# Softmax division moved from the attention weights to the loaded context, and a four-tile adjacency buffer for the first head

### What does this kernel compute?

```python
q, k, v = (split_heads(x @ w + b) for w, b in ...)        # 16 x 8 x 512 x 48
scores = einsum('bhqd,bhkd->bhqk', q, k) * 48 ** -0.5 + adj[:, None]
attn = softmax(scores, axis=-1)
ctx = einsum('bhij,bhjd->bhid', attn, v)
x1 = rmsnorm(x + ctx @ wo + bo) * alpha1 + gamma1
y = rmsnorm(x1 + silu(x1 @ w1 + b1) @ w2 + b2) * alpha2 + gamma2
out = layernorm(x + y)
```

### What does the change do?

The logits are now negated (their minimum is the negated maximum, and the exponential takes scale -1), the weights stay unnormalised, and the sixteen columns between a head's high and low values are ones instead of zeros, so that the product with the values also yields each query's sum, sixteen times. The context is stored as seven groups of 16 rows per head, loaded with one DMA, its sums inverted on VectorE (128x512), its parts added and then multiplied on GpSimd. The value bias is added after that, in the split. wo's rows are permuted to suit. The adjacency buffer of the first head holds all four query tiles. The program is built with a DMA scratch of 1024.

```diff
-        self.ctx_a = sb("ctx_a", [P, KT, N])
-        self.ctx_b = sb("ctx_b", [P, KT, N])
+        self.ctx_raw = sb("ctx_raw", [P, CTX_PARTS, N])
+        self.inv_sum = sb("inv_sum", [P, N])
...
+    def invert_sums(self, nc, dve, b):
+        dve.wait_ge(self.ctx_loaded, DMA * (b + 1))
+
+        wait_past(dve, self.ctx_divided, KT * b)
+        nc.vector.reciprocal(self.inv_sum[:, :], self.ctx_raw[:, KT, :]).then_inc(self.sum_inverted, 1)
+
+    def divide_context(self, pool, b):
+        pool.wait_ge(self.ctx_loaded, DMA * (b + 1))
         for k in range(KT):
-            pool.tensor_tensor(self.ctx_a[:, k, :], self.ctx_a[:, k, :], self.ctx_b[:, k, :], ALU.add)\
-                .then_inc(self.ctx_summed, 1)
+            pool.tensor_tensor(self.ctx_raw[:, k, :], self.ctx_raw[:, k, :], self.ctx_raw[:, KT + 1 + k, :], ALU.add)\
+                .then_inc(self.ctx_added, 1)
+        pool.wait_ge(self.sum_inverted, b + 1)
+        for k in range(KT):
+            pool.wait_ge(self.ctx_added, KT * b + k + 1)
+            pool.tensor_tensor(self.ctx_raw[:, k, :], self.ctx_raw[:, k, :], self.inv_sum[:, :], ALU.mult)\
+                .then_inc(self.ctx_divided, 1)
...
-        adj_first = sb("adj_first", [P, 2, N])
+        adj_first = sb("adj_first", [P, TT, N])
...
-                for part, row in enumerate((0, LO)):
-                    sp.dma_start(ctx_dram[b, part, h * DH:(h + 1) * DH, :],
-                                 ctx_stage[row:row + DH, h % 2, :]).then_inc(ctx_stored[h % 2], DMA)
+                sp.dma_start(ctx_dram[b, h * ROWS:(h + 1) * ROWS, :, :].rearrange("r k n -> k r n"),
+                             ctx_stage[0:V_COLS, h % 2, :]).then_inc(ctx_stored[h % 2], DMA)
...
-                        wait_apart(sp, logits_ready, score_no(b, 0, 1), zeroed)
-                        load_adj(adj_first[:, :, :], b + 1, 0, adj_first_loaded)
+                        wait_apart(sp, logits_ready, score_no(b, 0, TT - 1), consts_loaded)
+                        load_adj_first(b + 1)
...
-            def normalise(b, h, pair):
-
-                at = ring(h, 2 * pair + 1)
-                wait_apart(pool, inv_done, pair_no(b, h, pair), consts_ready)
-                pool.tensor_scalar(probs[:, at, :], probs[:, at, :], inv_sum[:, at:at + 1], None,
-                                   ALU.mult).then_inc(probs_ready[1], 1)
-
             def batch(b, last=False):
                 for p in range(PAIRS):
-                    for pair in pairs_of(b, p + AHEAD - 1):
-                        normalise(*pair)
                     if p in XT_AT and not last:
                         xT_low(b + 1, p - XT_AT[0])
                     if p == 6 and last:
-                        shared.sum_context(pool, 0)
-
-            pool.memset(bv_c[:, :], 0.0).then_inc(zeroed, 1)
-            pool.memset(v_s[:, :, :, DH:LO].bitcast(FP32), 0.0).then_inc(consts_ready, 1)
+                        shared.divide_context(pool, 0)
+
+            pool.memset(v_s[:, :, :, DH:LO].bitcast(FP32), 1.0).then_inc(consts_ready, 1)
...
-                act.wait_ge(neg_max_ready, pair_no(b, h, qt // 2))
-                nc.scalar.activation(probs[:, at, :], probs[:, at, :], ACT.Exp,
-                                     bias=neg_max[:, at:at + 1], accum_out=row_sum[:, at:at + 1])\
-                  .then_inc(exp_done, 1)
+                wait_apart(act, logits_ready, score_no(b, h, qt), consts_ready)
+                nc.scalar.activation(probs[:, at, :], probs[:, at, :], ACT.Exp, scale=-1.0,
+                                     bias=neg_max[:, at:at + 1]).then_inc(exp_done, 1)
...
-                nc.scalar.activation(ctx_stage[0:V_COLS, h % 2, :], ps_g[bank][0:V_COLS, :], ACT.Identity,
-                                     bias=bv_c[0:V_COLS, h:h + 1]).then_inc(ctx_staged, 1)
+                nc.scalar.activation(ctx_stage[0:V_COLS, h % 2, :], ps_g[bank][0:V_COLS, :], ACT.Copy)\
+                  .then_inc(ctx_staged, 1)
...
-                    rows = adj_first[:, qt, :] if h == 0 and pair == 0 else adj_s[:, qt, :]
+                    rows = adj_first[:, qt, :] if h == 0 else adj_s[:, qt, :]
...
                     nc.vector.tensor_tensor_reduce(out=probs[:, at, :], in0=ps_s[qt % 2][:, :],
-                                                   in1=rows, scale=1.0, scalar=-BIG,
-                                                   op0=ALU.add, op1=ALU.max,
-                                                   accum_out=row_max[:, at:at + 1]).then_inc(logits_ready, 1)
...
+                                                   in1=rows, scale=-1.0, scalar=BIG,
+                                                   op0=ALU.add, op1=ALU.min,
+                                                   accum_out=neg_max[:, at:at + 1]).then_inc(logits_ready, 1)
...
                     pT_low(b, p // 2, p % 2)
-                    for pair in pairs_of(b, p + AHEAD - 1):
-                        normalise(*pair)
+                    if p == 6 and last:
+                        shared.invert_sums(nc, dve, 0)
...
-                for i in range(2):
-                    pe.wait_ge(probs_ready[i], pair_no(b, h, pair))
+                pe.wait_ge(exp_done, score_no(b, h, 2 * pair + 1))
...
+            sp.dma_start(bv_c[:, :], bvT).then_inc(bv_loaded, DMA)
             load_x1_rows(0)
...
-                nc.scalar.activation(ctx_hi[:, k, :], ctx_a[:, k, :], ACT.Copy).then_inc(ctx_hi_done, 1)
+                nc.scalar.activation(ctx_hi[:, k, :], ctx_raw[:, k, :], ACT.Identity,
+                                     bias=bv_c[:, k:k + 1]).then_inc(ctx_hi_done, 1)
...
+                    if first and j == 1:
+                        shared.invert_sums(nc, dve, 1)
...
+                    if t == 0 and two_more:
+                        shared.invert_sums(nc, dve, b + 2)
...
-    nc = _bacc.Bacc("TRN2", target_bir_lowering=False, num_devices=1)
+    nc = _bacc.Bacc("TRN2", target_bir_lowering=False, num_devices=1, dynamic_dma_scratch_size=1024)
```

More of the change, by code:

```diff
@@ L54 @@
 V_COLS = LO + DH
+ROWS = 16
+assert H * ROWS == P and DH == KT * ROWS and LO == DH + ROWS
+CTX_PARTS = V_COLS // ROWS
 STACK_DMAS = [2 * len(heads_of_tile(t)) for t in range(KT)]
@@ L152, in __init__, with attention_phase @@
         self.wo_lo = sb("wo_lo", [P, KT, D], FP32R)
-        self.ctx_a = sb("ctx_a", [P, KT, N])
-        self.ctx_b = sb("ctx_b", [P, KT, N])
+        self.ctx_raw = sb("ctx_raw", [P, CTX_PARTS, N])
+        self.inv_sum = sb("inv_sum", [P, N])
         self.ctx_loaded = stack.enter_context(nc.semaphore("ctx_loaded"))
-        self.ctx_summed = stack.enter_context(nc.semaphore("ctx_summed"))
+        self.sum_inverted = stack.enter_context(nc.semaphore("sum_inverted"))
+        self.ctx_added = stack.enter_context(nc.semaphore("ctx_added"))
+        self.ctx_divided = stack.enter_context(nc.semaphore("ctx_divided"))
     def load_context(self, sp, ctx_dram, b):
[L159 to L164, removed]
-        for k in range(KT):
-            pool.tensor_tensor(self.ctx_a[:, k, :], self.ctx_a[:, k, :], self.ctx_b[:, k, :], ALU.add)\
-                .then_inc(self.ctx_summed, 1)
-def attention_phase(nc, shared, xT, adj, wq, bqT, wk, bkT, wv, bv, wo, ctx_dram):
+        sp.dma_start(self.ctx_raw[:, :, :], ctx_dram[b]).then_inc(self.ctx_loaded, DMA)
+    def invert_sums(self, nc, dve, b):
[4 more added lines that the diff above has]
+        pool.wait_ge(self.ctx_loaded, DMA * (b + 1))
+        for k in range(KT):
+            pool.tensor_tensor(self.ctx_raw[:, k, :], self.ctx_raw[:, k, :], self.ctx_raw[:, KT + 1 + k, :], ALU.add)\
[5 more added lines that the diff above has]
+                .then_inc(self.ctx_divided, 1)
+def attention_phase(nc, shared, xT, adj, wq, bqT, wk, bkT, wv, wo, ctx_dram):
     ctx = ExitStack()
@@ L216, in attention_phase @@
         adj_loaded = [sem(f"adj_loaded{i}") for i in range(2)]
-        adj_first_loaded = sem("adj_first_loaded")
-        zeroed = sem("zeroed")
+        adj_first_loaded = [sem(f"adj_first_loaded{i}") for i in range(2)]
         consts_ready = sem("consts_ready")
@@ L232, in attention_phase @@
         logits_ready = sem("logits_ready")
-        neg_max_ready = sem("neg_max_ready")
         exp_done = sem("exp_done")
-        inv_done = sem("inv_done")
-        probs_ready = [sem(f"probs_ready{i}") for i in range(2)]
         transposed = sem("transposed")
@@ L246, in attention_phase @@
         wo_split = sem("wo_split")
-        wo_raw = shared.ctx_a[:, :, 0:D]
+        wo_raw = shared.ctx_raw[:, 0:KT, 0:D]
         def score_no(b, h, qt):
@@ L283, in load_adj, with load_adj_first @@
                 sp.dma_start(tile, rows.rearrange("(t p) k -> p t k", p=P)).then_inc(loaded, DMA)
+            def load_adj_first(b):
+                for pair in range(2):
+                    load_adj(adj_first[:, 2 * pair:2 * pair + 2, :], b, pair, adj_first_loaded[pair])
             def load_adj_pair(b, pair):
```

(75 more changed lines are left out.)

26 lines of the change are left out of this document (1 added, 25 removed).

### Where does the old version spend its time?

How to read it: one execution, slowest core, us unless ns; L and a number is a source line. 1 busy time by engine, 2 the same in 40 slices (tenths; PEclk the granted TensorE clock), 3 DMA queues, 4 the chain that set the end, 5 groups by cost and what they waited for, 6 DMA issues and landing times. The chain is left out here.

```text
span 2011.0 us, 37267 instructions
## 1 busy us (share of the span) xinstructions
PE 1950.1 (97%) x10336; PEld 1695.2 (84%) x10336; DVE 1454.2 (72%) x3022; ACT 1231.2 (61%) x2408; POOL 1007.0 (50%) x1005
## 2 busy tenths in 40 slices
PE   7999999999999999999986999999999999999998
PEld 5788888888888888888875899999999999999997
DVE  6898888988998889988985555555655555655644
ACT  4888788877888788877874344344433343444432
POOL 3444444443444434444444566555565666555643
PEclk9999999999999999999997999999999999999999
DMA  7444554445444554445424222222211122222011
GB/s 211 122 131 127 147 151 122 114 133 164 122 131 124 143 161 114 126 126 161 130 73 153 88 74 74 78 78 78 78 47 44 70 74 78 78 78 78 16 40 40
DMA packets 114581, 210.12 MB, mean 104 GB/s; under 512 B 18160, under 2 KB 46576, under 8 KB 114544
## 3 DMA queue, kind: packets, MB, share of 16 engines
q1 hardware_dynamic: 114544, 209.67, 35.6%
HBM read 96.35 MB, written 37.75 MB: 67 GB/s over the span
## 5 line engine op out<-in xcount | busy, mean ns | idle before, releaser
L379 POOL TENSOR_SCALAR probs<-probs,inv_sum 128x512 f32<-128x512 f32 x256 | 402.1, 1571 | 504.0 <-DVE inv_sum L552 502.4
L447 ACT ACTIVATE probs<-probs,neg_max 128x512 f32<-128x512 f32 x512 | 364.6, 715 | 75.3 <-DVE neg_max L546 74.8
L538 DVE CUSTOM_DVE_ANT_0 probs<-ps_s,adj_s 128x512 f32<-128x512 f32 x480 | 309.4, 681 | 40.3 <-DMA adj_s<-in_adj 37.2
L564 DVE TENSOR_TENSOR pT_lo<-ps_t,pT_hi 128x1024 fp32r<-128x1024 f32 x256 | 312.0, 1219 | 28.2 <-ACT pT_hi L455 27.5
L455 ACT ACTIVATE pT_hi<-ps_t 128x1024 fp32r<-128x1024 f32 x256 | 261.3, 1021 | 85.3 <-PE ps_t L688 83.3
L1156 DVE TENSOR_TENSOR h_lo<-hidden,h_hi 128x512 fp32r<-128x512 f32 x192 | 166.6, 868 | 175.4 <-ACT h_hi L1062 174.9
L688 PEld LDWEIGHTS ps_t<-ident,probs 128*128 128x128 f32 x2048 | 239.4, 140 | 36.2 <-DVE probs L558 2.4
L688 PE MATMUL ps_t<-ident,probs 128*128 128x128 f32 x2048 | 265.9, 273 | 1.5 <-DVE probs L558 1.5
L1271 PE MATMUL ps_y<-w_hi,h_hi 128*128 128x384 f32 x768 | 257.9, 336 | 0.0
L1271 PE MATMUL ps_y<-w_hi,h_lo 128*128 128x384 f32 x768 | 256.6, 334 | 0.0
L1271 PE MATMUL ps_y<-w_lo,h_hi 128*128 128x384 f32 x768 | 256.6, 334 | 0.0
(11 more groups left out here) (104 smaller groups left out, 4131.4 us busy)
## 6 DMA issues: line engine op xcount, KB each, us to landing
q_both<-stage_q SPq DMA_DIRECT2D x192, 192.0 KB, 3.7
ctx_dram<-ctx_stage SPq DMA_DIRECT2D x256, 96.0 KB, 2.0
k_hl<-stage_k SPq DMA_DIRECT2D x192, 96.0 KB, 2.4
adj_s<-in_adj SPq DMA_DIRECT2D x32, 512.0 KB, 3.7
xT_raw<-in_xT SPq DMA_DIRECT2D x16, 768.0 KB, 4.7
ctx_a<-ctx_dram SPq DMA_DIRECT2D x16, 768.0 KB, 4.6
ctx_b<-ctx_dram SPq DMA_DIRECT2D x16, 768.0 KB, 6.1
x<-in_x SPq DMA_DIRECT2D x16, 768.0 KB, 5.8
```

Of the source, the lines that this page charges most:

```text
L379: pool.tensor_scalar(probs[:, at, :], probs[:, at, :], inv_sum[:, at:at + 1], None, ALU.mult).then_inc(probs_ready[1], 1)
L447: nc.scalar.activation(probs[:, at, :], probs[:, at, :], ACT.Exp, bias=neg_max[:, at:at + 1], accum_out=row_sum[:, at:at + 1])\
L538: nc.vector.tensor_tensor_reduce(out=probs[:, at, :], in0=ps_s[qt % 2][:, :], in1=rows, scale=1.0, scalar=-BIG, op0=ALU.add, op1=ALU.max, ...
L564: nc.vector.tensor_tensor(pT_lo[:, h % 2, s, :, :].rearrange("p q k i -> p (q k i)"), ps_t[pair][:, :, :].rearrange("p q n -> p (q n)"), p ...
```

### How long did it take before?

| | |
|---|---|
| time, median of 3 | 2014.05 us (2013.85 to 2014.87) |
| the profiled execution | 2012.8 us, span 2011.0 us |
| TensorE busy | 1950.1 us, 97% |
| VectorE busy | 1454.2 us, 72% |
| ScalarE busy | 1231.2 us, 61% |
| GpSimd busy | 1007.0 us, 50% |
| GpSimd scaling of the weights | 402.1 us, 1571 ns each, x256 |
| VectorE scaling of the weights | 155.8 us, 609 ns each, x256 |
| end of attention, start of the second phase | about 1056 and 1059 us |

### Faster or slower?

The edit saved 1.4% of the run time.

The changed kernel takes 1987.66 us (1986.12 to 1989.46, four runs) beside 2014.46 us for the kernel before; the ratio is 0.9864 with a 95% interval from 0.9847 to 0.9881. The gain of about 27 us is more than twice the forecast 10.5 us.

What follows compares the result with a forecast made beforehand. TensorE was taken to bound both halves, with only its idle time to win. 2014.05 - 9 (middle of attention) - 2.5 (prologue and last batch) + 1 (seam) = about 2003.5 us, range 1997.5 to 2009.5.

Steps and rivals of the forecast that it cites:

- The step that failed: TensorE, attention and feed-forward: only its idle time can be won; its weight loads' 33.6 us of waits largely overlap matmuls.
- 2.5 us more from the first and the last batch: Prologue and last attention batch: 2 to 3 us won; 3.2 us at the latter's end are the same wait.
- Adjacency term: Middle of attention: the logits' 37.2 us wait for the adjacency goes, VectorE's work shrinks; 9 us of some 13 idle.
- The scaling taken off VectorE and GpSimd: Attention: 402.1 us on GpSimd and 155.8 us on VectorE removed, mostly off the path, running two pairs ahead of the transposes.
- about 1 us was charged for the seam: Seam: context split waits for a bias load, x rows' constants queue behind, a reciprocal enters VectorE's backlog; 1 us cost.
- the 0.7 to 4 us taken: VectorE: one added 128x512 reciprocal per batch, without a row in the profile, assumed to take 0.7 to 4 us.
- the reciprocals and multiplications hide: Feed-forward loop: the added reciprocal and three GpSimd multiplications per batch hide, with VectorE busy 56% and GpSimd 58%.
- The strongest way to the slower side: Attention: smaller DMA scratch or one-piece store lengthens transfers by 1 us per batch; with reciprocal stalls about 2022 us; slower 0.05.

### Why the direction was right and the size wrong

**The main cause is the adjacency buffer.** With the four-tile buffer alone (and the DMA scratch of 1024, which no run separates from it) the kernel took 1990.51 us, 0.9866 of the time before; with the whole change 0.9864. VectorE's logits for the second half of head 0 had waited for adj_s, 37.2 us in 14 waits, and that held the score banks and TensorE. The trace shows why the load was late: it was issued at 538.68 us, behind eight copies of q that took the queue from 531.13 us on, and VectorE got it at 542.99 us. The last logits that read the old rows had ended at 533.80 us, so the buffer stood free for 4.9 us, and for 4.6 to 5.3 us in the other batches. Reading both halves of head 0 from a buffer filled in the batch before takes that load off the path. Issuing the load ahead of the copies was not tried; it might have won part of the same time without a larger buffer.

**The step that failed: TensorE's idle time was taken as all that can be won.** The prediction saw 8.8 us of waits on TensorE and 33.6 us on its weight loads, held that the latter largely overlap matmuls, and took 9 us of some 13 idle us, with 2.5 us more from the first and the last batch. In fact attention became 31.6 us shorter. A matmul of 512 columns is recorded as some 390 ns long, but in flow the next starts 230 ns after it, so a matmul may start up to 160 ns late (an estimate, 390 less 230) and the profile shows no idle time. The kernel before shows it (start, length):

```profile
508.12 0.39 PE L701 MATMUL ps_g<-pT_hi,v_s 128*112 128x512 f32 x1
508.35 0.40 PE L701 MATMUL ps_g<-pT_lo,v_s 128*112 128x512 f32 x1
508.76 0.50 PE L676 MATMUL ps_s<-k_hl,q_both 96*128 96x512 f32 x1
509.10 0.40 PE L678 MATMUL ps_s<-k_hl,q_both 96*128 96x512 f32 x1
509.37 0.50 PE L676 MATMUL ps_s<-k_hl,q_both 96*128 96x512 f32 x1
```

From 508.35 to 508.76 pass 0.41 us instead of 0.23, and no wait is listed. The waits of the weight loads did show it: from 60 to 1000 us 33.6 us on the scores and 8.2 us on the projections, 42 us, against 31.6 us won; that is nearer than the 9 us, but no exact price. In a stretch of 600 us TensorE was busy 592.90 us with 3234 matmuls before, 599.87 us with 3302 once the buffer was larger, and 600.00 us with 3336 after the whole change: the last step won 1% of matmuls where the busy share had nothing left to give.

**Adjacency term: mechanism right, size wrong.** The prediction said that VectorE's wait for the adjacency holds the scores, and gave it most of 9 us. Alone it won 22.5 us of the span, 21.4 of them in attention: about 15 us at the pair where the wait is, and nearly 6 us three pairs later, at the next batch's projection of the values, whose bank waits for VectorE's low part of k. Both were gone with the buffer alone.

**The scaling taken off VectorE and GpSimd: said to be mostly off the path, and so it is, but not quite.** Without it, and without the small steps that belong to it, attention ends another 10.2 us earlier. An average of 89% for VectorE hid a short pair: pair 4 of a batch's 16 has neither projections nor a product with the values, TensorE does it in 1.81 us after the change, and VectorE needs more than that. Four of VectorE's rows there (before), and GpSimd's in the same microseconds:

```profile
504.53 0.68 DVE L538 CUSTOM_DVE_ANT_0 probs<-ps_s,adj_s 128x512 f32<-128x512 f32 x1
...
505.25 1.05 DVE L546 TENSOR_SCALAR neg_max<-row_max 128x2 f32<-128x2 f32 x1
506.22 1.21 DVE L564 TENSOR_TENSOR pT_lo<-ps_t,pT_hi 128x1024 fp32r<-128x1024 f32 x1
507.35 0.75 DVE L558 TENSOR_SCALAR probs<-probs,inv_sum 128x512 f32<-128x512 f32 x1
```

```profile
505.00 1.28 POOL L372 TENSOR_TENSOR xT_lo<-xT_raw,xT_hi 128x512 fp32r<-128x512 f32 x1 [1.37 <-ACT xT_hi L433]
506.26 1.56 POOL L379 TENSOR_SCALAR probs<-probs,inv_sum 128x512 f32<-128x512 f32 x1
```

A step on two columns that takes 0.17 us elsewhere took 1.05 us and ended at 506.30, when GpSimd's instruction ended at 506.28; the scaling took 0.75 us beside GpSimd and 0.48 us elsewhere. With a 128x512 scaling per pair put back on VectorE, without dependencies, attention grew by 3.0 us; with GpSimd's put back too, by 8.8 us. Part of the 8.8 us lies in the start-up and in the first and the last batch; in the fourteen batches between, the two instructions brought back 5.5 of 8.9 us. So about 60% of the gain there is the two engines' work and what it does to VectorE. The rest was not tested: it may be the small steps on two columns, ScalarE's readout of the sums, or the chain of dependencies through the sums. How much is held time and how much work isn't separated either; beside GpSimd the added instruction on VectorE took 565 ns on average instead of 478.

On the held instructions, the Trainium skill's page Advanced Engine Details and Errata, section VectorE Performance Modes, says that VectorE's second port to SBUF is shared with GpSimd and that instructions of the two which use it block each other; the 1.05 us row agrees, while VectorE's pT_lo, which reads PSUM, kept its 1.2 us beside GpSimd.

**Costs: about 1 us was charged for the seam, where attention ends and the second phase begins; 6.6 us were paid, and more in the last attention batch.** One 128x512 reciprocal takes 3.34 us, within the 0.7 to 4 us taken. At the start of the second phase it stands in VectorE's backlog, and TensorE's wait for the second context grew from 1.0 to 5.6 us. With a copy in its place the wait was 3.2 us. Up to the first activation of the hidden layer, with the bias load ahead of all others, the second phase was 0.4 us later. Between the last matmul of attention and the second phase 1.6 us were added. In the later batches the reciprocals and multiplications hide, as predicted: a batch of the second phase takes 57.27 us before and after. In the last attention batch one does not hide: TensorE stood idle for 2.25 us behind it, and then its granted clock was 0.72 for 5 us and 0.60 for another 5 us, which by estimate cost 3.4 us. So the batch takes 57.9 us after 57.7, though its 3.2 us of waits for the scores are gone, and the gain that the prediction took from it did not come; the first batch won 3.5 us. Against the kernel with the buffer alone (span 1988.5 us), the division's move wins 10.2 us up to the end of attention and gives 7.7 us back after it, a net 2.5 us.

**The strongest way to the slower side was real, and the buffer hid it.** The prediction named the one-piece context store, or the smaller DMA scratch, as what might lengthen transfers on which the scores wait. Without the large buffer the rest of the change took 2054.33 us, 1.96% more than the kernel before, with 69.7 us of waits for the adjacency. TensorE's idle time behind them brought its granted clock down to 0.50 for 48 us in all between 60 and 1000 us, by estimate some 24 us of time. With the store laid out as 112 contiguous rows instead of 7 times 16 attention ended at 1042.9 instead of 1092.4 us. So the store's shape is worth 49.5 us where the adjacency is on the path, the clock's share included; both kernels had the small scratch. In the changed kernel the loads are still slow (6.0 us against 3.7 for adj_s), and nobody waits for them.

The Trainium skill's page DMA: Bandwidth & Descriptors, section "Why a DMA increments its semaphore by 16 and not by 1", says that the number of DMA engines a transfer uses is the largest one up to 16 that divides the slowest dimension of both its sides; by that rule it is 7 for 7 x 16 rows against 112, and 16 for 112 against 112 (estimates from the page's rule). The traces agree. In their records of DMA packets, while the 7 x 16 store ran alone, 6 to 8 of its packets were in flight from 553.9 to 554.7 us, and 14 to 17 from 532.2 to 532.6 us for the store of 112 rows. The landings agree in direction (the adjacency behind it 5.8 us, then 4.3 us).

### What carries over to other kernels?

On a matmul-bound stretch read the waits of the weight loads and count matmuls per microsecond at both ends; a busy share of 99% can still hide 2% of lost starts. Count a stall of TensorE at more than its length: here idle times of 2 to 3 us were in most cases followed by a stretch at half clock. When a change bundles a buffer with a rewrite, price the buffer alone first: here a second half of one buffer was nearly the whole gain, and the rewrite without it, with its store of 7 x 16 rows, was a loss. Look for the short step in which the helper engine needs longer than the bounding one, since an average over the loop doesn't show it, and keep the slowest dimension of a store large, above all when a load on the path follows it in the queue.

### What the hardware did that was not expected

- A tensor_scalar of 128x2 on VectorE took 1.05 us instead of 0.17 us beside a GpSimd instruction and ended with it.
- A context store of 224 KB shaped 7 x 16 rows kept the issuing queue 0.86 us, and the adjacency load behind it landed in 5.8 us; as 112 rows the store kept it 0.36 us and the load landed in 4.3 us.
- A 128x512 fp32 reciprocal on VectorE takes 3.34 us, a copy of the same tile 0.42 us.
- Ten of 14 idle times of TensorE of 2.2 to 3.0 us were followed by a granted clock of 0.50, for 48 us in all; one of 2.25 us in the changed kernel was too.
- Loading the context with eight transfers of 224 KB instead of one of 1792 KB raised the median landing from 7.4 to 9.0 us and cost 97.6 us in the second phase, part of it at half clock.
